# Expert weights prepared in half-size pieces, placed by attention steps, with four raw buffers

## The edit

Every `reduce`, `hi` and `lo` is cut in two (a = 0, 1), each over 128 x 1024. The maxima of the two parts meet in the first operation of `scales`. The list of fixed places is replaced by a walk along the finished step list: after certain steps of attention (`DVE_ROOM`, `ACT_ROOM`) up to so many pieces are put in as their conditions allow, and what an expert still lacks is put in right ahead of its first multiplication. Raw halves have four buffers instead of three, so that all of experts 0 and 1 is loaded during image 0; the fourth takes 8 KB per partition, and GpSimd's scratch for DMA is set to 8192 bytes. The turning of the chosen indices on TensorE (`turni`) and their copy on VectorE (`index`) are no longer one step: one attention step lies between them, except at the last group.

```diff
+DVE_ROOM = {5: 1, 6: 3, "norm1": 1, 1: 1, 3: 1, "norm2": 1, 12: 1}
+ACT_ROOM = {1: 1, 2: 1, 12: 2, 5: 1, 6: 1, 8: 1, 9: 1, 10: 1}
...
         if s == 1 and calm(g - 1):
+            put(0, ("turni", g - 1))
+        put(GAP[9], ("attn", i, 9))
+        if s == 1 and calm(g - 1):
             put(0, ("index", g - 1))
-        put(GAP[9], ("attn", i, 9))
...
-def prepare_steps():
...
-    for n in range(2, NE):
-        for key, step in ((("mm1", n - 2, 7), ("reduce", n, 0)), (("mm2", n - 2, 0, 0), ("reduce", n, 1)),
-                          (("mm2", n - 2, 1, 1), ("scales", n)), (("mm1", n - 1, 3), ("hi", n, 0)),
-                          (("mm1", n - 1, 5), ("lo", n, 0)), (("mm1", n - 1, 7), ("hi", n, 1)),
-                          (("mm1", n, 1), ("lo", n, 1))):
-            at.setdefault(key, []).append(step)
-    return at
+def with_preparation(steps):
+    pieces_of = [(n, k, a) for n in range(NE) for k in range(2) for a in range(2)]
...
+    def may(step):
+        kind, n = step[0], step[1]
+        if kind == "reduce":
+            return passed(("attn", 0, 0), 4) if n < 2 else passed(("lo", n - 2, step[2], 1), 4)
+        if kind == "scales":
+            return passed(("reduce", n, 1, 1), 1)
+        if kind == "hi":
+            done = ("mm1", n - 2, FO - 1) if step[2] == 0 else ("mm2", n - 2, DH - 1, 1)
+            return passed(("scales", n)) and (n < 2 or passed(done))
+        return passed(("hi",) + step[1:])
...
+    for step in steps:
+        if step[0] == "mm1" and step[1] < NE and step[2] == 0:
+            force(("lo", step[1], 0, 1))
+        if step[0] == "mm2" and step[1] < NE and step[2:] == (0, 0):
+            force(("lo", step[1], 1, 1))
+        put(step)
+        if step[0] == "attn":
+            clock += 1
+        where = step[2] if step[0] == "attn" else step[0]
+        if where in DVE_ROOM:
+            place("scales")
+        for _ in range(ACT_ROOM.get(where, 0)):
+            place("hi")
+        for _ in range(DVE_ROOM.get(where, 0)):
+            place("lo", "reduce")
+    return merged
...
-        raw2 = sb("raw2", [P, 2, WH])
+        raw3 = sb("raw3", [P, 3, WH])
...
-            return raw[(2 * n + k) % 3]
+            return raw[(2 * n + k) % 4]
...
+                    if s == 1 and calm(g - 1):
+                        pe.wait_ge(c_idx, g)
...
-                        act.activation(split_half(n, k, 0), half_of(n, k), ACT.Copy, scale=wscale[:, n % 2, k:k + 1])\
+                        act.activation(split_half(n, k, 0)[:, a, :], half_of(n, k)[:, a, :], ACT.Copy,
+                                       scale=wscale[:, n % 2, k:k + 1])\
...
-                    last = dve.tensor_reduce(am[:, n % 2, k:k + 1], half_of(n, k), AX.XY, ALU.max,
+                    last = dve.tensor_reduce(am[:, n % 2, o:o + 1], half_of(n, k)[:, a, :], AX.X, ALU.max,
...
-                    dve.scalar_tensor_tensor(split_half(n, k, 1), half_of(n, k), wscale[:, n % 2, k:k + 1],
-                                             split_half(n, k, 0), ALU.mult, ALU.subtract).then_inc(p_lo, 1)
+                    dve.scalar_tensor_tensor(split_half(n, k, 1)[:, a, :], half_of(n, k)[:, a, :],
+                                             wscale[:, n % 2, k:k + 1], split_half(n, k, 0)[:, a, :],
+                                             ALU.mult, ALU.subtract).then_inc(p_lo, 1)
...
-    nc = _bacc.Bacc("TRN2", target_bir_lowering=False, num_devices=1)
+    nc = _bacc.Bacc("TRN2", target_bir_lowering=False, num_devices=1, dynamic_dma_scratch_size=8192)
```

More of the change, by code:

```diff
@@ L205, in attention_steps @@
         if g and s == 0 and not calm(g - 1):
+            put(0, ("turni", g - 1))
+        put(GAP[12], ("attn", i, 12))
+        if g and s == 0 and not calm(g - 1):
             put(0, ("index", g - 1))
-        put(GAP[12], ("attn", i, 12))
         if i + 1 == FIRST[g + 1]:
@@ L215, in attention_steps @@
     put(0, ("topk", g))
+    put(0, ("turni", g))
     put(0, ("index", g))
@@ L239, in expert_steps, with passed, put, place @@
     return parts + [steps]
-def prepare_steps():
[L245 to L251, removed]
-        at.setdefault(key, []).append(step)
-    for n in range(2, NE):
-        for key, step in ((("mm1", n - 2, 7), ("reduce", n, 0)), (("mm2", n - 2, 0, 0), ("reduce", n, 1)),
-                          (("mm2", n - 2, 1, 1), ("scales", n)), (("mm1", n - 1, 3), ("hi", n, 0)),
-                          (("mm1", n - 1, 5), ("lo", n, 0)), (("mm1", n - 1, 7), ("hi", n, 1)),
-                          (("mm1", n, 1), ("lo", n, 1))):
-            at.setdefault(key, []).append(step)
-    return at
+def with_preparation(steps):
+    pieces_of = [(n, k, a) for n in range(NE) for k in range(2) for a in range(2)]
+    todo = {kind: [(kind,) + piece for piece in pieces_of] for kind in ("reduce", "hi", "lo")}
+    todo["scales"] = [("scales", n) for n in range(NE)]
+    merged, at, clock = [], {}, 0
+    def passed(step, distance=0):
+        return step in at and clock >= at[step] + distance
+    def may(step):
[8 more added lines that the diff above has]
+        return passed(("hi",) + step[1:])
+    def put(step):
+        merged.append(step)
+        at[step] = clock
+    def place(*kinds):
+        for kind in kinds:
+            if todo[kind] and may(todo[kind][0]):
+                put(todo[kind].pop(0))
+                return
+    def force(last):
+        n = last[1]
+        for kind, end in (("reduce", ("reduce", n, 1, 1)), ("scales", ("scales", n)), ("hi", ("hi",) + last[1:]),
+                          ("lo", last)):
+            while end in todo[kind]:
+                put(todo[kind].pop(0))
+    for step in steps:
[14 more added lines that the diff above has]
+    return merged
@@ L269, in plan @@
 def plan():
-    front, parts, at = attention_steps(), expert_steps(), prepare_steps()
+    front, parts = attention_steps(), expert_steps()
     steps, back, share, done, spent = [], [], 0.0, 0.0, 0.0
@@ L276, in put @@
         steps.append(step)
-        steps.extend(at.get(step, []))
     for k, (gap, step) in enumerate(front):
@@ L293, in plan @@
         put(left)
-    return steps
+    return with_preparation(steps)
 def build(nc, x, txt, We, be, pos, Wq, Wk, Wv, W1, W2, gnw, gnb, gate, w1, w2, const, out):
@@ L402, in build @@
         h1 = sb("h1", [P, 2, 2, FO, SL], F16)
-        raw2 = sb("raw2", [P, 2, WH])
+        raw3 = sb("raw3", [P, 3, WH])
         holes = h1[:, :, :, :, :].rearrange("p e k f n -> p e (k f n)").bitcast(F32)
-        raw = [raw2[:, k, :].rearrange("p (a b) -> p a b", a=2) for k in range(2)]
+        raw = [raw3[:, k, :].rearrange("p (a b) -> p a b", a=2) for k in range(3)]
         raw.append(holes[:, :, FO * SL // 2:FO * SL // 2 + WH // 2])
         def half_of(n, k):
-            return raw[(2 * n + k) % 3]
+            return raw[(2 * n + k) % 4]
         def hidden(e):
@@ L429, in build @@
         aam, aamr, apw, apinv, ascale = (sb("attn_" + n, [P, 2]) for n in ("am", "amr", "pw", "pinv", "scale"))
-        am = sb("am", [P, 2, 2])
-        amr = sb("amr", [P, 2])
+        am = sb("am", [P, 2, 4])
+        amr = sb("amr", [P, 4])
         amc = sb("amc", [P, 2])
@@ L452, in build @@
         d_w = [[sem(f"d_w{k + 1}_{e}") for e in ("even", "odd")] for k in range(2)]
-        d_raw = [sem(f"d_raw{k}") for k in range(3)]
+        d_raw = [sem(f"d_raw{k}") for k in range(4)]
         d_out = [sem("d_out0"), sem("d_out1")]
@@ L519, in load_raw @@
                         if k == 0:
-                            sp.dma_start(dst[:, a, :], w1[n, P * a:P * (a + 1), :]).then_inc(d_raw[(2 * n + k) % 3], 16)
+                            sp.dma_start(dst[:, a, :], w1[n, P * a:P * (a + 1), :]).then_inc(d_raw[(2 * n + k) % 4], 16)
                         else:
@@ L523, in load_raw @@
                                          w2[n, FF // 2 * a:FF // 2 * (a + 1), :].rearrange("(o p) d -> p o d", p=P))\
-                                .then_inc(d_raw[(2 * n + k) % 3], 16)
+                                .then_inc(d_raw[(2 * n + k) % 4], 16)
                 def place(g):
@@ L562, in _ @@
                             load_raw(1, 0)
+                            load_raw(1, 1)
                     elif step[0] == "attn" and step[2] == 11:
@@ L587, in _ @@
                         place(step[1])
[L588 to L591, removed]
+                    elif step[0] == "lo" and step[3] == 1:
+                        n, k = step[1:3]
+                        sp.wait_ge(p_hi[k], 2 * n + 2)
+                        sp.wait_ge(p_lo, 4 * n + 2 * k + 2)
                         sp.dma_start(wscr[n, k], wr[:, n % 2, k, :, :].rearrange("p a b -> p (a b)"))\
                             .then_inc(p_out[n % 2], 16)
-                        if 2 * n + k + 3 < 2 * NE:
-                            load_raw((2 * n + k + 3) // 2, (k + 1) % 2)
+                        if n + 2 < NE:
+                            load_raw(n + 2, k)
                 for k in range(2):
@@ L707, in mix @@
```

(38 more changed lines are left out.)

## The program it belongs to

```python
n, t, d = x.shape                       # 32, 324, 256
k = int(2.0 * t / 8)                    # 81 tokens per expert and image
probs = jax.nn.softmax(jnp.einsum('ntd,ed->nte', x, gate_w), axis=-1)
g, m = jax.lax.top_k(probs.transpose(0, 2, 1), k)
xin = x[batch_idx, m]
h = jnp.einsum('nekd,edf->nekf', xin, w1)          # w1: 8 x 256 x 1024, float32
h = jax.nn.gelu(h, approximate=False)
h = jnp.einsum('nekf,efd->nekd', h, w2)            # w2: 8 x 1024 x 256, float32
out = jnp.zeros((n, t, d)).at[batch_idx, m].add(g[..., None] * h)
```

## Baseline

| what | value |
|---|---|
| time, median of 3 runs | 1994.72 us (1991.45 to 1996.81) |
| the profiled execution: time, span | 1997.23 us, 1995.4 us |
| its mean granted clock of TensorE | 0.948 |
| busy: PE, DVE, ACT, POOL | 87%, 66%, 41%, 38% |
| POOL's indirect stores to the output | 200, 1775 ns each |
| POOL's indirect loads of token rows | 256, 1086 ns each |

### Profiler output for the unedited kernel

How to read it: one execution, slowest core, us unless ns; L and a number is a source line. 1 busy time by engine, 2 the same in 40 slices (tenths; PEclk the granted TensorE clock), 3 DMA queues, 4 the chain that set the end, 5 groups by cost and what they waited for, 6 DMA issues and landing times. The chain is left out here.

```text
span 1995.4 us, 38396 instructions
## 1 busy us (share of the span) xinstructions
PE 1729.9 (87%) x15238; PEld 1336.9 (67%) x15238; DVE 1322.5 (66%) x3275; ACT 810.5 (41%) x1502; POOL 768.0 (38%) x598
## 2 busy tenths in 40 slices
PE   4887786678989999999989998999899999889887
PEld 2565675567766777777767776677677777566576
DVE  3776776886678667776677667866686566644432
ACT  1121423434434445444444443434434444345454
POOL 0102332125433554235432643355424552455354
PEclk9998877879999999999999999999999999899999
DMA  9774686658767887688766876788767875455575
GB/s 131 168 188 62 109 193 142 135 140 183 161 147 145 162 176 165 131 161 173 166 124 130 174 163 147 134 170 175 160 132 148 165 164 145 99 159 150 151 226 153
DMA packets 215468, 304.64 MB, mean 153 GB/s; under 512 B 60642, under 2 KB 189882, under 8 KB 196858
## 3 DMA queue, kind: packets, MB, share of 16 engines
q1 hardware_dynamic: 139186, 123.86, 37.9%
q10 hardware_dynamic: 20552, 135.65, 20.1%
q0 software_dynamic: 55552, 42.68, 13.1%
HBM read 242.52 MB, written 59.41 MB: 151 GB/s over the span
## 5 line engine op out<-in xcount | busy, mean ns | idle before, releaser
L818 PE MATMUL pf<-xin,wr 128*128 128x324 f16 (+1 forms) x3456 | 494.5, 291 | 78.7 <-ACT h1f L959 62.5
L1442 POOL DMA_INDIRECT out_dram<-y,slout x200 | 354.9, 1775 | 466.3 <-ACT y L987 358.8
L840 PE MATMUL pf<-h,wr 128*128 128x324 f16 (+1 forms) x3456 | 468.2, 292 | 0.0
L818 PEld LDWEIGHTS pf<-xin,wr 128*128 128x128 f16 x3456 | 317.3, 99 | 207.2 <-ACT h1f L959 70.6
L959 ACT ACTIVATE h1f<-pf,wsc 128x324 f32<-128x324 f32 (+1 forms) x576 | 279.2, 497 | 330.3 <-PE pf L818 311.8
L1295 DVE SCALAR_TENSOR_TENSOR h<-h1f,wsc,h 128x648 f16<-128x648 f32 (+1 forms) x288 | 248.5, 872 | 229.7 <-ACT h L967 226.0
L840 PEld LDWEIGHTS pf<-h,wr 128*128 128x128 f16 x3456 | 320.6, 100 | 114.5 <-issue 3.3
L1427 POOL DMA_INDIRECT xg<-x_split,idx x256 | 278.0, 1086 | 285.2 <-DVE idx L1267 144.1
L611 PE MATMUL pa<-we,xt 128*98 128x256 f32 x768 | 176.7, 387 | 0.2 <-ACT xt L918 0.2
L976 ACT COPY yT<-pf 128x324 f32<-128x324 f32 (+1 forms) x144 | 55.2, 400 | 287.2 <-PE pf L840 286.6
L967 ACT ACTIVATE h<-h1f,wsc 128x648 f16<-128x648 f32 (+1 forms) x216 | 167.5, 775 | 7.0
(11 more groups left out here) (148 smaller groups left out, 2296.1 us busy)
## 6 DMA issues: line engine op xcount, KB each, us to landing
wr<-w_split ACTq DMA_DIRECT2D x128, 1024.0 KB, 6.3
xt<-in_x_dram SPq DMA_DIRECT2D x160, 196.0 KB, 6.4
xt<-in_x_dram SPq DMA_DIRECT2D x96, 189.0 KB, 11.1
w_split<-wr SPq DMA_DIRECT2D x16, 1024.0 KB, 5.1
raw<-in_L_ffn_w_dram SPq DMA_DIRECT2D x22, 512.0 KB, 7.7
xe<-in_x_dram SPq DMA_DIRECT2D x32, 196.0 KB, 8.9
out_dram<-h SPq DMA_DIRECT2D x32, 196.0 KB
x_split<-xhl SPq DMA_DIRECT2D x32, 196.0 KB
```

The source lines that it names most:

```text
L818: last = pe.matmul(pf[:, m % 2, 0:n], wr[:, e % 2, 0, wp, o:o + P], xin[:, e % 2, hf, xp, 0:n], start=k == 0, stop=k == 5)
L840: last = pe.matmul(pf[:, 2 + dh, 0:n], wr[:, e % 2, 1, wp, o:o + P], hidden(e)[:, hp, f, :], start=k == 0, stop=k == 3 * FO - 1)
L1442: pool.indirect_dma_start(out=out_rows, out_offset=bass.IndirectOffsetOnAxis(ap=slout[0:n, g % 2, e % NE, c:c + 1], axis=0), in_=y[0:n, e ...
```

## Expected

TensorE was taken to set the time over most of the span, with TensorE and VectorE waiting for each other during weight preparation; some 25 us less there, nothing certain from the clock, gave about 1970 us, range 1947 to 1992.

## Measured

Slower: a run takes 0.59% more time than it did.

| | before | after |
|---|---|---|
| median of 20 runs each | 1993.44 us | 2001.6 us (1994.63 to 2012.6) |
| ratio, 95% interval | | 1.0059 (1.0042 to 1.0075) |
| profiled execution: time, span | 1997.23 us, 1995.4 us | 2010.93 us, 2009.1 us |
| busy PE, DVE (page) | 1729.9, 1322.5 us | 1729.2, 1333.1 us |

The kernel became slower by 0.6% by that ratio; the two medians by themselves stand as 1.0041. TensorE's work is the same to 0.7 us, VectorE's grew by 10.6 us, and the profiled execution's span by 13.7 us.

A forecast was written before the change was run, and what follows sets the result against it.

The forecast's parts named there:

- the rest follow the attention steps, so that at most a few short pieces lie ahead of any operation: During weight preparation: pieces beyond the first four experts' early work go after attention steps, in pieces of about 1.2 us.
- the 25 us: From 150 to 450 us: TensorE about 80% instead of 73% busy would do the same work some 25 us sooner.
- The 7.5 us for qT: During weight preparation: TensorE's wait once for qT, held up by a 2.28 or 2.35 us piece in VectorE's queue.
- A few us were expected: At the index copy: taking it out of VectorE's wait for TensorE was worth a few us in all.
- The way named to a slower kernel: First images' attention and GpSimd's transfers in 8 groups: added delays give about 2008 us; slower by over 0.3%: 0.11.

## Afterwards

### Why the prediction was wrong

**Main cause.** The kernel got slower because the weights of experts 4 to 7 were prepared right in front of their first multiplication: TensorE stood 10.8, 9.7, 13.9 and 6.8 us there, 41.2 us in all, against 8.0 us before the change. With those pieces put in a few steps earlier, the same work and no other edit, the gaps were at most 0.5 us and the ratio to the kernel before went from 1.0059 to 0.9948, some 22 us.

**The step that failed** is "the rest follow the attention steps, so that at most a few short pieces lie ahead of any operation", said of the pieces of experts 4 to 7. The walk gives each image a fixed number of places and uses one only if a piece's conditions hold at that moment. From the start of the expert pass in image 3 until expert 0 has left its half of the weight buffer, no high part may be written, so no low part, so no raw buffer comes free: places pass empty. What was missing for experts 4 to 7 was then forced in, 17 pieces. The prediction went by the rule for places and not by the list that it makes. A piece by itself is short (1.21 and 1.28 us), but a chain through GpSimd, VectorE, ScalarE and VectorE is not: ahead of expert 5 it took 6.1 us, from GpSimd's reduction at 354.85 us to the matmul at 360.98 us. There only the second high and low part were forced; the rest had been placed just ahead of them, and the reduction itself had begun 7.2 us after its last input. In the kernel with the pieces put in earlier it began at 341.36 us and expert 5 at 350.85 us, so that the chain ran beside other matmuls.

The Trainium skill, "VectorE: DVE Perf Modes", section "Why `tensor_reduce` can't reduce along partition axis", states that VectorE has no path between partitions and names GpSimd for that. The trace agrees as far as it goes: the maxima cross the partitions on GpSimd, and ahead of expert 5 VectorE sat idle for 1.82 us until that was done.

**TensorE was forecast to go from 73% to about 80% busy from 150 to 450 us.** It went the other way: six windows of 50 us add up to 211.4 of 300 us, 70%, against 219.2 us, 73%. That idle time was there to be won was right, but the 25 us put on it were too much even with the placing mended: with the pieces of experts 4 to 7 a few steps earlier TensorE was busy 225.4 of those 300 us, 75%, the stretch from image 0 to 9 took 454 us instead of 460.6, and the ratio of 0.9948 is worth some 10 us.

**TensorE's waits before the change were put down to the length of a piece.** The 7.5 us for qT were the longest single wait behind that. The trace of before, looked at closer, shows VectorE idle for 6.01 us until 333.80 us, waiting for a raw load; 4.4 us of TensorE's wait, which began at 329.39 us, fall into that time, and only the rest into the 2.29 us reduce and the qT behind it. A late load into three buffers made most of this wait; with four buffers and whole pieces the longest wait for qT there was 1.4 us.

**A few us were expected from parting the copy of the indices from their turning on TensorE**; none were seen: image 9 to 31 took 1207.4 us before and 1209.4 us after, in single executions. This part of the change wasn't run alone.

**The way named to a slower kernel**, some us at the start from pieces among the attention of the first images and 1 to 2 us in each group from the halved scratch, was half right, and its 2008 us lie nearer to the result by luck, as the pieces ahead of experts 4 to 7 are not in it. Pieces among the attention of the first images did cost, 16.8 us up to image 3; 8.6 us of that stretch are one wait of TensorE behind a reduce whose raw load had not landed. But it was back by image 6: the stretch from image 0 to 6 took 287.9 us against 291.9 before. GpSimd's indirect transfers, feared to wait for the smaller scratch, took 1768 and 1060 ns against 1775 and 1086 ns.

The Trainium skill, "Perfetto Trace Analysis", section "Roofline", says that a kernel whose matmul and memory use are both low is bound by stalls and dependencies. The trace agrees for the stretch in question: TensorE 59% busy from 350 to 450 us, at 128 and 95 GB/s beside 152 GB/s of the later span; and putting the pieces in earlier without changing the work (VectorE 133.59 and 133.44 us, TensorE 129.09 and 128.32 us) made the stretch from image 6 to 9 15 us shorter.

### What to carry to other kernels

When work is placed by a rule with a deadline ("if not placed by then, put it in here"), print the list that the rule makes and look at what meets the deadline: forced work stands right in front of its user, with its whole chain of engines open, and a deadline a few steps ahead of the use added no work here and was worth 1.1%. A wait that is named after an engine should be followed once more: what that engine was waiting for may be a load, and then the cure is a buffer and not a shorter instruction.

### What the runs showed of the hardware

GpSimd's reduction over partitions is recorded with 0.39 us, but ahead of expert 5 in the changed kernel its result came at 355.2 us when the last reduce it needed had ended at 347.7 us. GpSimd issued transfers until 348.9 us; the 5.94 us idle before the instruction have no releaser in the trace. Its line also carries a record of a change of GpSimd's configuration, here at 348.51 us:

```profile
L1517 POOLq MODIFY_POOL_CONFIG  x16: 1/12/752, 49.9 to 419.8; - x16
L1517 POOL PARTITION_ALL_REDUCE amr<-am x8: 385/389/574, 67.3 to 432.2; - x8
```

Such a record stands ahead of each of the 56 reductions of the weights' maxima in the seven traces, and the shortest distance from the one to the other is 5.58 us; ahead of expert 5 it was 6.34 us, with the input ready before the record. Whether the change of configuration is what takes this time wasn't tested.

Halving an instruction doesn't halve it: 128 x 1024 against 128 x 2048 took 1.21 against 2.28 us (reduce), 1.28 against 2.35 us (low part), and on ScalarE 1.14 against 1.99 us (high part).
